# A gated recurrent block: time steps laid out by halves of 32, state products on row quarters, and the loop over passes written out

**Profile.** The page is one execution under the profiler, slowest core; times in us unless marked ns, Lnnn a source line. Parts: engine busy times, 40 slices in busy tenths (PEclk is TensorE's granted clock), DMA queues, the critical chain, the costliest instruction groups (busy, mean ns, idle before and its releaser), DMA issues.

```text
span 809.6 us, 17634 instructions
## 1 busy us (share of the span) xinstructions
PE 772.3 (95%) x4817; PEld 594.1 (73%) x4817; DVE 614.8 (76%) x1412; ACT 338.5 (42%) x669; POOL 568.5 (70%) x650
## 2 busy tenths in 40 slices
PE   6999999999999999999999999999999999999972
PEld 4777778687777867778677777778777687777752
DVE  6787777968678687777868778696877968778863
ACT  7534534444453353434344453353443444442321
POOL 4767868587676857767487775858768586786843
PEclk9999999999999999999999999999999999999996
DMA  4222141332414223141332414224141332413232
GB/s 117 79 66 66 47 133 57 105 105 49 136 36 120 78 78 107 47 135 53 105 101 52 130 39 123 73 68 127 36 145 41 104 104 52 131 43 102 82 105 63
DMA packets 79034, 69.60 MB, mean 86 GB/s; under 512 B 40307, under 2 KB 66686, under 8 KB 78974
## 3 DMA queue, kind: packets, MB, share of 16 engines
q1 hardware_dynamic: 78830, 68.86, 29.2%
q10 hardware_dynamic: 144, 0.13, 0.1%
HBM read 60.57 MB, written 8.39 MB: 85 GB/s over the span
## 4 chain that ended last, share of the span: by engine, by line
PE 69%; issue 10%; DVE 10%; POOL 6%; SPq 2%; ACT 1%; DMA 1%; POOLq 0%; DVEq 0%; ACTq 0%
PE vbank L433 13%; PE xbank L433 11%; PE vbank L618 10%; PE vbank L466 5%; POOL temporal L1069 5%; PE abank L633 5%; PE xbank L560 5%; PE xbank L570 4%; PE abank L433 4%; PE abank L590 3%; PE xbank L602 3%; PE abank L579 2%; DVE blended L1318 1%; DVE y L1295 1%; PE abank L518 1%
## 5 line engine op out<-in xcount | busy, mean ns | idle before, releaser
L1069 POOL TENSOR_TENSOR temporal<-temporal,prod 128x480 f32<-128x480 f32 (+14 forms) x480 | 352.3, 734 | 148.5 <-DVE prod L1199 119.9
L433 PE MATMUL vbank<-mods,lagw 128*128 128x512 f32 (+8 forms) x864 | 225.5, 377 | 0.7 <-POOL mods L1037 0.7
L433 PEld LDWEIGHTS vbank<-mods,lagw 128*128 128x128 f32 x864 | 139.1, 189 | 33.3 <-issue 19.4
L1197 DVE TENSOR_TENSOR prod<-vbank,g 128x480 f32<-128x480 f32 (+7 forms) x256 | 136.2, 532 | 20.9 <-PE vbank L466 14.4
L1318 DVE TENSOR_TENSOR blended<-vbank,bw 128x512 f32<-128x512 f32 x192 | 121.7, 682 | 29.8 <-PE vbank L618 29.2
L618 PE MATMUL vbank<-grows,modrows 64*128 64x256 f32 x768 | 100.8, 394 | 1.4 <-DVE prod L1197 0.9
L433 PE MATMUL xbank<-xs,wg 128*128 128x512 f32 x360 | 95.4, 407 | 5.0 <-DVE y L1264 5.0
L1092 POOL TENSOR_TENSOR rows<-y,rows 128x1024 f32<-128x1024 f32 x30 | 71.6, 2387 | 31.0 <-DVE y L1264 29.5
L466 PE MATMUL vbank<-mod,lagw_far 128*128 128x32 f32 (+6 forms) x448 | 90.7, 284 | 0.0
L618 PEld LDWEIGHTS vbank<-grows,modrows 64*128 64x128 f32 x768 | 68.7, 186 | 22.5 <-issue 12.7
L466 PEld LDWEIGHTS vbank<-mod,lagw_far 128*128 128x128 f32 x448 | 80.2, 188 | 2.8
(11 more groups left out here) (137 smaller groups left out, 1174.5 us busy)
## 6 DMA issues: line engine op xcount, KB each, us to landing
rows<-in_rows SPq DMA_DIRECT2D x128, 192.0 KB, 3.4
w<-in_w SPq DMA_DIRECT2D x256, 64.0 KB, 2.7
xT<-in_xT SPq DMA_DIRECT2D x16, 512.0 KB, 3.7
xn<-in_x SPq DMA_DIRECT2D x16, 512.0 KB, 3.6
out_dram<-y SPq DMA_DIRECT2D x15, 512.0 KB, 3.2
blended<-in_wgT SPq DMA_DIRECT2D x1, 512.0 KB, 5.5
out_dram<-y SPq DMA_DIRECT2D x2, 256.0 KB, 2.2
blended<-in_wsT SPq DMA_DIRECT2D x1, 256.0 KB, 4.7
```

The source lines that it names most:

```text
L433: last = pe.matmul(out, w(a), x(b), start=start and i == 0, stop=stop and i == 2)
L1069: pool.tensor_tensor(to, to, frm, ALU.add).then_inc(lags_added, 1)
L1197: last = dve.tensor_tensor(to[:, :, NK * j:T], bank[:, :, NK * j:T], g[s.par][:, e, :, 0:T - NK * j], ALU.mult)
```

**Timings so far.**

| | before |
|---|---|
| time, median of 3 runs | 811.0 us (810.61 to 811.15) |
| time of the profiled execution | 811.37 us |
| its span on the core | 809.6 us |
| mean granted clock of TensorE | 0.99 |
| TensorE busy | 772.3 us (95%) |
| VectorE busy | 614.8 us (76%) |
| GpSimd busy | 568.5 us (70%) |
| ScalarE busy | 338.5 us (42%) |
| mean DMA traffic | 86 GB/s |

**Computes.**

```python
ctx = causal_ema(x, tau_ctx)                       # h = alpha * h + b, step by step
wg = sigmoid(concat([x, ctx]) @ Wg.T + bg)
gated = x * wg
h1 = gelu(x @ Wn1.T + bn1)
mod = 0.5 + sigmoid(h1 @ Wn2.T + bn2)              # 128 modulators a step
traces = causal_ema(gated * mod_d, tau_d)          # for each d of 128
temporal = sum_d traces_d * softmax(blend)_d
soma = gelu(x @ Wsoma.T + bsoma)
out = (soma * sigmoid(temporal @ Wtemp.T + btemp)) @ Wout.T
x = x + layernorm(out)
x = x + layernorm(x + relu(x @ W1[lang] + b1) @ W2[lang] + b2)
```

**Modification.** Inside a pass the steps are ordered by halves of 32 (two chunks) and not by whole sequences of 64 (four chunks), and in sequences 4 to 7 the two halves are swapped. So the rows that the states of the first two boundaries need (the first half of a sequence) lie in four different quarters of the 128 partitions for four sequences. These states are now computed from 32 rows in place of 64, eight products in one burst into four banks; the third boundary's keep 64 rows. The rows of the carried sums come out in another order, so that each of the two evictions of `carry` fills parts of all three of its slots. VectorE's instructions that follow the steps' order are split by halves of the tile. The stages stand in a new order on each engine, and the loop over passes is written out. The core of the diff:

```diff
+NI = 2
+HSEQ, HT = SEQ * NK // NI, NI * L
...
 ACT_FILLS = fills("""
-    n1:0 grows:0-1 n2:0-1 yT:0-1 w1:0-1 carry:0 soma:0 carry:1 soma:1
+    grows:0 n1:0 yT:0 n2:0-1 yT:1 grows:1 w1:0 soma:0 w1:1 carry:0 soma:1 carry:1
 """)
 DVE_FILLS = fills("""
-    lag0:0-1 modT:0 lag0:2-8 lag1:0-1 state0:0-1 lag1:2 state0:2-5 lag1:3-5 state1:0-1 lag1:6 state1:2-5
-    lag1:7-8 carryT:0-2
+    lag0:0-2 modT:0 lag0:3-8 lag1:0-3 state0:0-3 lag1:4-6 state0:4-5 state1:0-3 lag1:7 state1:4-5 lag1:8
+    carryT:0-2
...
+        def half_of(ap, h):
+            return ap[:, h * HALF:(h + 1) * HALF]
+
+        def by_chunk_step(half_ap, h):
+
+            blocks = half_ap.rearrange("c (b p k) -> c b k p", k=NI, p=L)
+            return blocks if h == 0 else blocks[:, ::-1, :, :]
+
+        def in_time(half_ap):
+            return half_ap.rearrange("c (b k p) -> c b k p", k=NI, p=L)
+
+        def early_rows(q, b):
+
+            first = b * T + q * HT
+            return slice(first, first + HT)
...
@@ -397,9 +404,8 @@
             one_pass(FILL)
             one_pass(FIRST)
             one_pass(SECOND)
-            with sp.Fori(0, LOOPS) as j:
-                for u in range(2):
-                    one_pass(loop_pass(j, u))
+            for n in range(2, TILES - 2):
+                one_pass(full_pass(n))
...
@@ -610,14 +616,24 @@
                     pe.wait_ge(dve_taken, s.dve("modT") + 1)
                 if i == 0:
                     pe.wait_ge(act_taken, s.act("grows", h) + 1)
-                fill_dve(s.dve(f"state{h}", 2 * i + 1))
-                for c in range(2):
-                    p, k = (2 * h + i, c) if i < 2 else (2 * h + c, NK - 2)
+                if i == 0:
+                    fill_dve(s.dve(f"state{h}", 3))
+                    for k in range(2):
+                        for q in range(2):
+                            for b in range(2):
+                                rows_b = early_rows(q, b)
+                                m = pe.matmul(v_bank(s, f"state{h}", 2 * q + b)[:, k * E:(k + 1) * E],
+                                              modrows[rows_b, k, h + 2 * q, :], grows[rows_b, h + 2 * q, :], start=True, stop=True)
+                                if k == 1:
+                                    m.then_inc(dve_filled, 1)
+                    return
+                fill_dve(s.dve(f"state{h}", 5))
+                for q in range(2):
                     for b in range(2):
-                        half = slice(b * T, (b + 1) * T)
-                        m = pe.matmul(v_bank(s, f"state{h}", 2 * i + b)[:, c * E:(c + 1) * E], modrows[half, k, p, :],
-                                      grows[half, p, :], start=True, stop=True)
-                        if c == 1:
+                        rows_b = slice(b * T, (b + 1) * T)
+                        m = pe.matmul(v_bank(s, f"state{h}", 4 + b)[:, q * E:(q + 1) * E], modrows[rows_b, NK - 2, h + 2 * q, :],
+                                      grows[rows_b, h + 2 * q, :], start=True, stop=True)
+                        if q == 1:
                             m.then_inc(dve_filled, 1)
             def carried(s, h):
@@ -636,14 +652,14 @@
                 for b in range(2):
                     for k in range(NK - 2):
                         for q in range(2):
-                            from_state(2 * k + q, 0, q, b, k)
+                            from_state(2 * (h ^ k) + q, 0, q, b, k)
                 for b in range(2):
                     for q in range(2):
                         last = from_state(2 * h + q, E, q, b, NK - 2)
                 last.then_inc(act_filled, 1)
             def carried_T(s, i):
-                pe.wait_ge(act_taken, s.act("carry", min(i, 1)) + 1)
+                pe.wait_ge(act_taken, s.act("carry", 1) + 1)
                 fill_dve(s.dve("carryT", i))
                 for e in range(EH):
                     last = pe.transpose(v_bank(s, "carryT", i)[:, e * P:(e + 1) * P], carry[:, i, e * P:(e + 1) * P], ident[:])
...
@@ -715,52 +731,49 @@
                 heavy(lag_banks, 0, 0, 2)
                 if s is FIRST:
                     front_soma(FILL, 0)
-                heavy(mod_turned)
-                if s is FIRST:
-                    pe.wait_ge(dve_const, dve_step("decays"))
-                tail(tail_temporal, 0)
-                if s is FIRST:
-                    front_soma(FILL, 1)
-                heavy(lag_banks, 0, 2, 5)
+                    pe.wait_ge(dve_const, dve_step("decays2"))
+                heavy(lag_banks, 0, 2, 3)
                 if s is FIRST:
                     biases_by_language()
+                    front_soma(FILL, 1)
+                tail(tail_temporal, 0)
+                heavy(mod_turned)
+                heavy(lag_banks, 0, 3, 5)
+                tail(tail_temporal, 1)
+                heavy(lag_banks, 0, 5, 7)
+                heavy(g_rows, 0)
+                heavy(lag_banks, 0, 7, 8)
                 front(front_n1)
-                tail(tail_temporal, 1)
-                heavy(g_rows, 0)
-                heavy(lag_banks, 0, 5, 7)
                 tail(tail_out, 0)
                 tail(tail_out, 1)
-                heavy(lag_banks, 0, 7, 9)
-                heavy(lag_banks, 1, 0, 1)
+                heavy(lag_banks, 0, 8, 9)
+                heavy(lag_banks, 1, 0, 3)
                 front(front_gate, 0, 0)
+                tail(tail_yT, 0)
+                heavy(lag_banks, 1, 3, 4)
+                front(front_gate, 0, 1)
+                front(front_mod)
+                heavy(states, 0, 0)
+                front(front_gate, 1, 0)
+                tail(tail_yT, 1)
                 heavy(g_rows, 1)
-                heavy(lag_banks, 1, 1, 2)
-                heavy(states, 0, 0)
-                front(front_mod)
-                heavy(lag_banks, 1, 2, 3)
-                front(front_gate, 0, 1)
-                tail(tail_yT, 0)
-                heavy(states, 0, 1)
-                heavy(states, 0, 2)
-                tail(tail_yT, 1)
-                heavy(lag_banks, 1, 3, 5)
-                front(front_gate, 1, 0)
+                heavy(lag_banks, 1, 4, 5)
                 front(front_gate, 1, 1)
                 tail(tail_w1, 0)
-                heavy(lag_banks, 1, 5, 6)
+                heavy(lag_banks, 1, 5, 7)
+                front(front_soma, 0)
+                heavy(states, 0, 1)
                 tail(tail_w1, 1)
                 tail(tail_w2, 0)
                 heavy(states, 1, 0)
                 heavy(carried, 0)
-                heavy(lag_banks, 1, 6, 7)
-                front(front_soma, 0)
+                tail(tail_w2, 1)
+                heavy(lag_banks, 1, 7, 8)
                 heavy(states, 1, 1)
-                heavy(states, 1, 2)
-                heavy(lag_banks, 1, 7, 9)
-                tail(tail_w2, 1)
+                heavy(lag_banks, 1, 8, 9)
+                front(front_soma, 1)
                 heavy(carried, 1)
                 heavy(carried_T, 0)
-                front(front_soma, 1)
                 heavy(carried_T, 1)
                 heavy(carried_T, 2)
...
@@ -920,16 +931,16 @@
                 if s is not FIRST and i == 0:
                     act.wait_ge(dve_filled, s.v0)
                 act.wait_ge(act_filled, s.act("grows", i) + 1)
-                act.activation(grows[:, 2 * i:2 * i + 2, :].rearrange("t a c -> t (a c)"),
-                               a_bank(s, "grows", i)[:], ACT.Copy).then_inc(act_taken, 1)
+                act.activation(grows[:, i::2, :], a_bank(s, "grows", i)[:].rearrange("t (a c) -> t a c", a=2), ACT.Copy).then_inc(act_taken, 1)
             def carried(s, i):
                 if s is not FIRST and i == 0:
                     act.wait_ge(dve_filled, s.v0)
                 act.wait_ge(act_filled, s.act("carry", i) + 1)
                 half = slice(i * P // 2, (i + 1) * P // 2)
-                act.activation(carry[:, 2 * i, :], a_bank(s, "carry", i)[:, 0:E], ACT.Copy)
-                act.activation(carry[half, 1, :], a_bank(s, "carry", i)[half, E:2 * E], ACT.Copy).then_inc(act_taken, 1)
+                other = slice((1 - i) * P // 2, (2 - i) * P // 2)
+                act.activation(carry[half, ::2, :], a_bank(s, "carry", i)[half, :].rearrange("r (a c) -> r a c", a=2), ACT.Copy)
+                act.activation(carry[other, 1, :], a_bank(s, "carry", i)[other, 0:E], ACT.Copy).then_inc(act_taken, 1)
...
@@ -944,28 +955,28 @@
                     if s.front:
                         stage(s, *k)
+                tail(temporal_gate, 0)
                 front(x_high)
-                tail(temporal_gate, 0)
                 tail(temporal_gate, 1)
+                tail(out_squares, 0)
+                heavy(g_rows, 0)
+                tail(out_squares, 1)
                 front(front_hidden)
-                tail(out_squares, 0)
-                tail(out_squares, 1)
-                heavy(g_rows, 0)
-                heavy(g_rows, 1)
+                tail(y_turned, 0)
                 front(front_mod)
```

(201 more changed lines are left out.)

28 lines of the change are left out of this document (12 added, 16 removed).

**After the run.** Change in run time: +0.55%.

The changed kernel took 815.05 us (median of 5 runs, 814.16 to 818.14), the kernel before 811.0 us beside it: the ratio is 1.0055, 95% interval 1.0034 to 1.0076. It is slower by half a per cent, although TensorE has less to do. The profiled execution has a span of 812.4 us, 2.8 us more than before.

A forecast was written before the change was run, and what follows sets the result against it. TensorE was taken to bound the kernel in the middle of the run, busy nearly all of each 47.8 us pass. 811 - 20 - 5 + 18 + 3 = 807, or 805 with part of the carry wait hidden; expected 805 us, between 794 and 818.

The forecast's parts named there:

- The bursts: State products of the first two boundaries: 32 rows four abreast, 80 ns an instruction for 125; 23 us over 16 passes, booked 20.
- The loop: TensorE's five waits on VectorE's y at the gate, one per back edge, vanish in unrolled code: 5.0 us less.
- The carry: Pass end: transposes of carried sums wait for ScalarE's second carry copy; TensorE stands still 1.1 us a pass, 18 us.
- The last term: Bursts needing four VectorE banks free at once, longer bank pauses and halved VectorE instructions: 0.1 to 0.3 us a pass, some 3.
- The prediction's way to slower: VectorE and GpSimd late at both bursts and the next pass's start: 1 us a pass more, near 820; slower 0.27.

**Why the prediction was wrong.**

The forecast was 805 us, faster; measured were 815.05 us against 811.0, slower by 0.55%. The prediction summed gains and losses of one pass in the middle of the run and multiplied by 16.

**The step that failed is the sum itself: it had no term for the filling of the pipeline**, the run up to the second pass. TensorE's first lag product of the second pass starts at 69.06 us; in the kernel before with only its loop written out it starts at 59.64 us. So the filling cost 9.4 us. From the two timelines of TensorE, the changed kernel first:

```profile
69.06 1.63 PE L439 MATMUL vbank<-mods,lagw 128*128 128x512 f32 x6
```

```profile
59.64 1.59 PE L433 MATMUL vbank<-mods,lagw 128*128 128x512 f32 x6
```

The largest piece is a single order: the product that picks the biases by language was moved ahead, and TensorE stood still 4.24 us for one-hot rows that VectorE makes only after its setup and three lag products. Right after the stall the granted clock was 0.53 over 7 us, where it is 1.00 in the same stretch with the product put later. Putting it after two more lag banks, and nothing else, took the kernel from 815.05 to 808.94 us and to a ratio of 0.9971 (0.9959 to 0.9983) to the kernel before. **That stall, 6.1 us with the lower clock behind it, is the main cause of the sign of the outcome**: without it the change is faster. The diff showed the moved call on TensorE, and on VectorE the one-hot rows moved behind two more lag products; the prediction did not follow the first pass through them.

On the clock the Trainium skill, "TensorE: Matmul & The Clock Gate" (Part 1: The HAM clock gate), says that TensorE runs at half its clock after it has been idle and gets it back by being busy; the trace agrees, with the 0.53 after the 4.24 us of stall and 1.00 from 35 us on.

**The bursts: right mechanism, undersized.** The prediction took 80 ns an instruction from the nearest row, a product on four column strips, and booked 20 us, 3 us less than that row gives because each load still has 128 weight columns; that cut was not borne out. The burst of sixteen handed over after 1.08 us, 67 ns each, and with the bursts put back to 64 rows the kernel took 839.97 us: they are worth 24.9 us. The sixteen weight loads of a burst take 0.74 us, 46 ns each; sixteen loads of 64 rows took 1.60 us in the kernel before, 100 ns each. The Trainium skill, "TensorE: Matmul & The Clock Gate" (LDWEIGHTS), says that loading 32 rows by 128 columns takes as long as 128 by 128, by its formula an estimate of 107 ns for 128 columns; in this burst they come 46 ns apart, so here that is not what a load costs. The same page of the Trainium skill (Part 3, The mechanism) says that a load overlaps with matmuls under way only when the row groups differ; the loads of this burst go to four row quarters.

**The loop: right mechanism, undersized.** Booked were 5.0 us, TensorE's five waits for VectorE's y at the gate. With the loop alone written out the kernel before took 801.39 us, 10.0 us less, of which 8.2 us show in the starts of the passes. The view of waits names only what one engine lost at one place; the distance of the starts of passes (49.10 us with a turn of the loop between, 47.85 without) shows more.

**The carry: the size was right, the cause only half of it.** Forecast were 1.1 us a pass and 18 us, because the transposes wait for ScalarE's second copy of the carry; TensorE waited 1.08 us sixteen times, 17.3 us. But the prediction's sum took that copy for the only thing at the end of a pass. The change also moved GpSimd's low parts of the modulators (an operand of the next lag product) to the end of GpSimd's pass, behind the second norm's statistics, and they end at nearly the same time. With the carry's wait taken away alone (the transposes reading a constant tile) the kernel took 812.44 us, only 2.6 us less, and TensorE waited 16.7 us for GpSimd; with the low parts early alone it took 816.68 us; with both, 798.16 us, 16.9 us less. So the new end of a pass costs 17 us, held by two chains at once, and eats two thirds of what the bursts bring. The prediction's way to slower had GpSimd late at the start of the next pass too, but as 1 us a pass more; it lies beside the carry and not on top of it.

**The last term: undersized, cause open.** For longer pauses between banks and the halved VectorE instructions the prediction booked 0.1 to 0.3 us a pass, some 3 us. In a pass the bursts give 1.5 us and the end costs 1.2 us (47.92 us, and 46.76 with both chains at its end off), yet the pass takes 0.2 us more than the 47.7 us before without the loop. That leaves a loss of some 0.5 us a pass, 7 us over 14 passes, as much as the stall. The traces bear the mechanism out only in part: no wait of TensorE's matmuls for VectorE returns in every pass, and at the bursts there are three in the whole run, 2.7 us. Its weight loads wait 0.5 us a pass for VectorE's blended states, 7.2 us in all, where a like wait in the kernel before with its loop written out was 0.3 us, 5.3 us in all. The stages also stand in a new order; no run isolated what takes the rest.

That the time came within some 10 us of the forecast is partly luck: bursts and loop together gave about 10 us more than booked, and this hid as much of the loss.

**Put together by place**, against the kernel before with its loop written out (spans 799.6 and 812.4 us): the filling +9.4 us, the 14 passes behind it, 47.9 us in place of 47.7, +3.2 us, the rest of the run +0.2 us, where the wait for adapter weights was 2.6 us shorter in the changed kernel's profile (1.6 against 4.2 us). The loop's 10.0 us less and these 12.8 us make the 2.8 us between the spans of the two kernels. Not isolated were the 3 to 5 us of the filling that are left when the bias product is put later (its move is worth 6.1 us by the medians, and the second pass starts 4.9 us earlier in the trace); waits of 1.5 and 0.8 us for VectorE's blended states in the first pass are part of it.

**What to carry to other kernels.**

When stages are reordered in a program whose first pass differs from the others, walk the first pass on its own: a product with one-off operands that moves ahead of its producer stops TensorE once, and it may run on at a lower clock after (here 4.24 us of stall and 0.53 of the clock over the next 7 us). When a wait is forecast at a point where several engines end, list all chains that end there; taking off the one that the profile names may only bring up the next, and the price shows only with both off (here 2.6 us less, nothing less, and 16.9 us less with both). A change of several parts is to be priced by its parts: here the loop written out alone was worth 10.0 us, and the rest of the change cost 13.7 us on top of that kernel.

**What the runs showed of the hardware that was not expected.**

Products of 32 rows in four row quarters, each quarter to its own bank, follow each other every 67 ns (a burst of sixteen hands over after 1.08 us), and those of 64 rows in two halves every 114 to 121 ns (1.82 and 1.93 us; all with 256 columns of f32). A turn of the loop over two passes lengthened a pass by 1.25 us in the trace (49.10 against 47.85 us); which engine's registers or branches take it was not looked into. And one wait at the very end, TensorE's for the adapter weights from DRAM, was 1.6 us in the profile of the changed kernel, 6.2 us in that of the kernel before and 4.2 us in that of the kernel before with its loop written out; such a wait can hide or feign a difference of a few microseconds between two profiles.
